# Causal attention with 48 product rows per head, even and odd heads in separate partition halves

### Which function is being tuned?

```python
scores = jnp.einsum('bqhd,bkhd->bhqk', q, k) * HEAD_DIM ** (-0.5)
scores = jnp.where(mask[None, None], -jnp.inf, scores)
w = jax.nn.softmax(scores, axis=-1)
return jnp.einsum('bhqk,bkhd->bqhd', w, v)
```

### What does the change do?

- The stacks have 48 product rows per head. The even heads of a group lie from partition 0, the odd ones from partition 64, so `qs` and `ks` are half as long, and a matmul contracts 48 or 51 rows instead of 125 or 128.
- In the global groups the list of "a" units alternates even and odd heads; score steps issue the masks of a pair first and then its two products, one in each half. Windowed score steps put even heads into one bank and odd heads into the other.
- Each stack load is split in two, one for each half: 24 loads a group instead of 12. The row maximum comes in two loads instead of one.
- `ks` gets its three rows of ones by six DMAs in the setup stage, and the GpSimd fills of both stacks are gone from the first feed-forward stage. `va` is shared by both attention stages and filled once, by ScalarE in the setup stage, instead of by GpSimd at the start of each.

```diff
-ROW_MAX = P - 3
+HALF = P // 2
+ROW_MAX = NPROD * HD
+ROW_END = ROW_MAX + 3
@@ setup
+            sp.wait_ge(ones_set, 1)
+            for half in range(2):
+                at = HALF * half + ROW_MAX
+                for r in range(RING):
+                    sp.dma_start(g.ks[at:at + 3, r, :, :], g.ones[:, :, :]).then_inc(g.ones_rows, 16)
+        @block.scalar
+        def _(act):
+            act.wait_ge(blank_set, 1)
+            act.copy(g.va[:, :, :, HD + 1:VW], g.blank[:, 0:1].unsqueeze(2).unsqueeze(3).to_broadcast([P, NT, H, VW - HD - 1])).then_inc(g.va_set, 1)
+            act.copy(g.va[:, :, :, HD:HD + 1], g.blank[:, 1:2].unsqueeze(2).unsqueeze(3).to_broadcast([P, NT, H, 1])).then_inc(g.va_set, 1)
...
+            pool.memset(g.ones[:, :, :], 1.0).then_inc(ones_set, 1)
@@ causal_attention
-                return [("win", gi, i, h) for i in range(TB) for h in (0, 2)] + [("turn", gi)]
-            return [("max", gi, h, q, c) for h in range(GH) for q in range(TB) for c in range(q // 4 + 1)] + [("turn", gi)]
+                return [("win", gi, i, odd) for i in range(TB) for odd in (0, 1)] + [("turn", gi)]
+            return [("max", gi, 2 * pair + odd, q, c) for pair in range(GH // 2) for q in range(TB) for c in range(q // 4 + 1)
+                    for odd in (0, 1)] + [("turn", gi)]
...
-                        src = scratch[b, w, part, GH * HD * gr:GH * HD * gr + GH * HD, :].rearrange("(h d) s -> d h s", d=HD)
-                        sp.dma_start(dst[HD * c:HD * c + HD, r, :, :], src).then_inc(stacked[r], 16)
+                        src = scratch[b, w, part, GH * HD * gr:GH * HD * gr + GH * HD, :].rearrange("(h o d) s -> o d h s", o=2, d=HD)
+                        for odd in range(2):
+                            at = HALF * odd + HD * c
+                            sp.dma_start(dst[at:at + HD, r, :, :], src[odd]).then_inc(stacked[r], 16)
...
-            pool.memset(va[:, :, :, HD + 1:VW], 0.0).then_inc(va_set, 1)
-            pool.memset(va[:, :, :, HD:HD + 1], 1.0).then_inc(va_set, 1)
-            pool.wait_ge(va_set, 2)
...
+                    w = 2 * P + (2 * WINDOW if i else 0)
+                    for odd in range(2):
+                        mm(ps[:, bank + odd, 0:w], g.ident16[:, :], g.win_kq[:, 0:w], True, True)
+                    for h in range(GH // 2):
+                        for odd in range(2):
+                            rows = rows_of(odd, ROW_END)
+                            last = mm(ps[:, bank + odd, P * h:P * h + P], ks[rows, r, h, P * i:P * i + P], qs[rows, r, h, P * i:P * i + P],
+                                      False, True, skip_group_check=True)
...
+                    diag = kb >= 4 * c
+                    if diag:
+                        for j in range(2):
+                            mm(ps[:, bank + j, off:off + P], g.ident16[:, :], g.mask_kq[:, :], True, True)
                     for j in range(2):
-                        last = mm(ps[:, bank + j, off:BANK], ks[0:P, r, h, P * kb:P * kb + P], qs[0:P, r, h, q0:BANK * c + BANK],
+                        rows = rows_of(j, ROW_END)
+                        last = mm(ps[:, bank + j, off:BANK], ks[rows, r, pair, P * kb:P * kb + P], qs[rows, r, pair, q0:BANK * c + BANK],
                                   not diag, True, skip_group_check=True)
```

More of the change, by code:

```diff
@@ L34 @@
 MASKED = -1e30
-BF16_ONES = float(np.array([0x3F803F80], np.uint32).view(np.float32)[0])
 Q_PARTS = (0, 0, 1, 1, 0, 2)
@@ L94, in setup @@
         base_set, ident_ready, masks_set = sem("base_set"), sem("ident_ready"), sem("masks_set")
-        cast = sem("cast")
+        cast, blank_set, ones_set = sem("cast"), sem("blank_set"), sem("ones_set")
+        g.ones_rows, g.va_set = sem("ones_rows"), sem("va_set")
         x_loaded = [sem(f"x_loaded{c}") for c in range(NC)]
@@ L106, in _ @@
                 sp.dma_start(w[:, :], inp["L0_attn_a_" + name]).then_inc(g.loaded, 16)
+            sp.wait_ge(ones_set, 1)
[8 more added lines that the diff above has]
+            act.copy(g.va[:, :, :, HD:HD + 1], g.blank[:, 1:2].unsqueeze(2).unsqueeze(3).to_broadcast([P, NT, H, 1])).then_inc(g.va_set, 1)
         @block.gpsimd
         def _(pool):
+            pool.memset(g.blank[:, 0:1], 0.0)
+            pool.memset(g.blank[:, 1:2], 1.0).then_inc(blank_set, 1)
             pool.memset(g.ident[:, :], 0.0).then_inc(base_set, 1)
@@ L116, in _ @@
                 pool.memset(m[:, :], 0.0).then_inc(base_set, 1)
-            for m in (g.win_qk, g.win_kq, g.win_prev):
-                pool.memset(m[:, :, :], 0.0).then_inc(base_set, 1)
-            pool.wait_ge(base_set, 10)
+            pool.memset(g.win_qk[:, :, :], 0.0).then_inc(base_set, 1)
+            pool.memset(g.win_kq[:, :], 0.0).then_inc(base_set, 1)
+            pool.wait_ge(base_set, 9)
             pool.affine_select(out=g.ident[:, :], in_=g.ident[:, :], compare_op=ALU.not_equal, fill=1.0, base=0,
                                pattern=[[-1, P]], channel_multiplier=1).then_inc(ident_ready, 1)
+            win_cur = g.win_kq[:, 0:2 * P].rearrange("p (h q) -> p h q", h=2)
+            win_prev = g.win_kq[:, 2 * P:2 * P + 2 * WINDOW].rearrange("p (h q) -> p h q", h=2)
             sel = [(g.head_mask[:, :], ALU.is_ge, 0.0, 0, [[-HD, H]], 1),
@@ L136, in _ @@
                    (g.win_qk[:, :, :], ALU.is_ge, MASKED, 0, [[0, 2], [1, P + WINDOW]], -1),
-                   (g.win_kq[:, :, :], ALU.is_ge, MASKED, 0, [[0, 4], [1, P]], -1),
-                   (g.win_kq[:, :, :], ALU.is_ge, MASKED, WINDOW, [[0, 4], [-1, P]], 1),
-                   (g.win_prev[:, :, :], ALU.is_ge, MASKED, WINDOW - P, [[0, 4], [-1, WINDOW]], 1)]
+                   (win_cur, ALU.is_ge, MASKED, 0, [[0, 2], [1, P]], -1),
+                   (win_cur, ALU.is_ge, MASKED, WINDOW, [[0, 2], [-1, P]], 1),
+                   (win_prev, ALU.is_ge, MASKED, WINDOW - P, [[0, 2], [-1, WINDOW]], 1)]
             for k, (t, op, fill, base, pattern, cm) in enumerate(sel):
@@ L496, in _, with expert_ffn @@
             tile_stats.finish(dve)
-def expert_ffn(nc, g, inp, name, fill_stacks=False):
+def expert_ffn(nc, g, inp, name):
     with ExitStack() as ctx:
@@ L512, in expert_ffn @@
         w_small, w1_loaded, w2_loaded = s("w_small"), s("w1_loaded"), s("w2_loaded")
-        attended, xa_ready, stacks_set = s("attended"), s("xa_ready"), s("stacks_set")
+        attended, xa_ready = s("attended"), s("xa_ready")
         up, h_ready, down, y_ready = s("up"), s("h_ready"), s("down"), s("y_ready")
@@ L620, in _ @@
         def _(pool):
[L621 to L630, removed]
             for e in range(NE):
@@ L650, in causal_attention @@
         rest = t("rest", [P, 2, BANK])
-        va = t("va", [P, NT, H, VW])
-        qs, ks = g.qs, g.ks
+        va, qs, ks = g.va, g.qs, g.ks
         pt_own = t("pt", [P, PTS - 4, 2 * BANK])
@@ L665, in causal_attention @@
         stored = [s(f"stored{b}") for b in range(B)]
-        v_ready, va_set = s("v_ready"), s("va_set")
+        v_ready = s("v_ready")
         stacked = [s(f"stacked{r}") for r in range(RING)]
@@ L780, in causal_attention @@
         win_keys = lambda i: (P * i - WINDOW if i else 0, P * i + P)
+        rows_of = lambda h, k: slice(HALF * (h % 2), HALF * (h % 2) + k)
+        n_stack = 16 * 4 * NPROD
         jobs = [(w, b, half) for b in range(B) for half in range(2) for w in range(2)]
@@ L826, in _ @@
                 if gi:
-                    pool.wait_ge(max_stacked, 16 * gi)
+                    pool.wait_ge(max_stacked, 32 * gi)
                 pool.dma_start(scratch_max[gi].rearrange("r p q -> p r q"), np3[:, gi % 2, :, :]).then_inc(max_stored, 16)
                 pool.wait_ge(max_stored, 16 * gi + 16)
-                pool.dma_start(qs[ROW_MAX:P, gi % RING, :, :], scratch_max[gi].rearrange("r (h i) q -> r h (i q)", h=GH)).then_inc(max_stacked, 16)
-            pool.wait_ge(max_stacked, 16 * len(groups))
+                by_head = scratch_max[gi].rearrange("r (h o i) q -> o r h (i q)", o=2, i=TB)
+                for odd in range(2):
+                    at = HALF * odd + ROW_MAX
+                    pool.dma_start(qs[at:at + 3, gi % RING, :, :], by_head[odd]).then_inc(max_stacked, 16)
+            pool.wait_ge(max_stacked, 32 * len(groups))
         @block.tensor
@@ L836, in _ @@
             mm = lambda o, l, r, a=True, z=True, **k: pe.matmul(o, l, r, start=a, stop=z, **k)
+            if windowed:
+                pe.wait_ge(g.ones_rows, 16 * 2 * RING)
+                pe.wait_ge(g.va_set, 2)
             for j, (w, b, half) in enumerate(jobs):
@@ L850, in _ @@
             pe.wait_ge(v_ready, NC)
-            pe.wait_ge(va_set, 2)
             def a_unit(u, unit):
@@ L860, in a_unit @@
                     r = gi % RING
-                    pe.wait_ge(stacked[r], 16 * 2 * NPROD * (gi // RING + 1))
+                    pe.wait_ge(stacked[r], n_stack * (gi // RING + 1))
                     n = min(BANK, P * (q + 1) - BANK * c)
@@ L865, in a_unit @@
```

(54 more changed lines are left out.)

### What did one profiled run look like?

The page is one execution under the profiler, slowest core; times in us unless marked ns, Lnnn a source line. Parts: engine busy times, 40 slices in busy tenths (PEclk is TensorE's granted clock), DMA queues, the critical chain, the costliest instruction groups (busy, mean ns, idle before and its releaser), DMA issues. The chain is left out here.

```text
span 1348.8 us, 23352 instructions
## 1 busy us (share of the span) xinstructions
PE 1117.9 (83%) x8339; PEld 796.9 (59%) x8339; DVE 862.2 (64%) x2942; ACT 585.0 (43%) x917; POOL 119.3 (9%) x125
## 2 busy tenths in 40 slices
PE   4881965898895953999999567999999958999997
PEld 2571733555553832899999532444444337999996
DVE  7889375846728366555565579777887354655653
ACT  2340541272261432554544130666556745555541
POOL 4335030000000100000000210000000000000000
PEclk9995977999996987899999878999999987999999
DMA  2003014122104020000000041011101000000001
GB/s 73 1 4 126 0 43 123 27 39 40 26 3 129 1 63 1 1 1 1 1 1 1 1 131 35 21 26 30 20 17 20 2 1 1 1 1 1 1 1 32
DMA packets 34684, 35.40 MB, mean 26 GB/s; under 512 B 3425, under 2 KB 25822, under 8 KB 34526
## 3 DMA queue, kind: packets, MB, share of 16 engines
q1 hardware_dynamic: 33550, 33.14, 9.7%
q0 software_dynamic: 1024, 0.79, 0.2%
HBM read 26.18 MB, written 7.73 MB: 25 GB/s over the span
## 5 line engine op out<-in xcount | busy, mean ns | idle before, releaser
L1476 DVE SCALAR_TENSOR_TENSOR r_z<-ps,r_comb,r_z 128x128 f32<-128x128 f32 x512 | 160.0, 342 | 182.8 <-issue 164.4
L1259 PEld LDWEIGHTS ps<-e_w,r_ht 128*128 128x128 f32 x2048 | 250.0, 193 | 11.8
L1259 PE MATMUL ps<-e_w,r_ht 128*128 128x128 f32 x2048 | 250.5, 276 | 0.0
L1037 DVE TENSOR_REDUCE cb_mx<-ps 128x1 f32<-128x512 f32 (+3 forms) x384 | 191.8, 552 | 40.6 <-PE ps L836 38.5
L1259 PE MATMUL ps<-r_xs,e_w 128*128 128x512 f32 x768 | 216.5, 419 | 0.0
L1346 ACT ACTIVATE r_ht<-ps 128x1024 f32<-128x1024 f32 x128 | 129.8, 1024 | 183.6 <-PE ps L1259 181.8
L836 PE MATMUL ps<-ks,qs 125*128 125x512 bf16 (+4 forms) x672 | 175.9, 312 | 3.1 <-DVE cb_mx L1037 1.2
L1259 PEld LDWEIGHTS ps<-r_xs,e_w 128*128 128x128 f32 x768 | 139.0, 194 | 24.8
L836 PE MATMUL ps<-qs,ks 128*128 128x128 bf16 (+4 forms) x840 | 149.9, 274 | 0.3 <-ACT xt L1001 0.2
L1001 ACT ACTIVATE cb_pt<-ps 128x1024 f32<-128x1024 f32 (+2 forms) x64 | 51.9, 811 | 91.0 <-PE ps L836 90.9
L836 PEld LDWEIGHTS ps<-ks,qs 125*128 125x128 bf16 x672 | 66.7, 101 | 41.6 <-DVE cb_mx L1037 13.4
(11 more groups left out here) (326 smaller groups left out, 1741.9 us busy)
## 6 DMA issues: line engine op xcount, KB each, us to landing
f_w<-in_L_ffn_w SPq DMA_DIRECT2D x16, 512.0 KB, 6.6
qs<-scratch SPq DMA_DIRECT2D x96, 64.0 KB
ks<-scratch SPq DMA_DIRECT2D x96, 64.0 KB
scratch<-ab_mixed SPq DMA_DIRECT2D x8, 384.0 KB, 3.5
scratch<-cb_mixed SPq DMA_DIRECT2D x8, 384.0 KB, 3.6
x<-n_L_attn_a_hidden_states SPq DMA_DIRECT2D x4, 256.0 KB, 3.9
la_raw<-in_L_ffn_w SPq DMA_DIRECT2D x1, 1024.0 KB, 9.5
out<-x SPq DMA_DIRECT2D x4, 256.0 KB, 2.9
```

Source lines behind the costliest of these rows:

```text
L1037: dve.tensor_reduce(mx[:, gi % 2, c, h, q:q + 1], ps[:, bank, 0:n], AX.X, ALU.max).then_inc(a_used, 1)
L1259: mm = lambda o, l, r, a=True, z=True: pe.matmul(o, l, r, start=a, stop=z)
L1476: dve.scalar_tensor_tensor(z[:, ti, :], ps[:, 4 + k % 2, P * i:P * i + P], comb[:, n % 2, i, e // EG, e % EG:e % EG + 1], z[:, ti, :], ALU ...
```

### What were the times without the change?

| what | value |
| --- | --- |
| median of 3 runs | 1351.05 us (1350.59 to 1351.77) |
| span of the profiled execution | 1348.8 us |
| TensorE (PE) busy in the span | 1117.9 us, 83% |
| VectorE (DVE) busy in the span | 862.2 us, 64% |
| ScalarE (ACT) busy in the span | 585.0 us, 43% |
| 880 to 920 us (stage cb): PE, DVE, ACT busy | 37.13, 31.56, 24.93 of 40 us, granted clock 1.00 |
| 300 to 330 us (stage ab): PE, DVE, ACT busy | 24.12, 17.99, 10.07 of 30 us, granted clock 0.94 |
| 800 to 840 us (start of cb): PE, DVE busy | 27.27, 35.57 of 40 us, granted clock 0.82 |

### What was predicted before the run?

It took VectorE's row maxima and TensorE's stream to bound the attention stages; -18 and -9 us from pairs, +3 setup, +4 stack loads and +1 early windowed groups gave -19 us, 1332 us, between 1312 and 1350.

### Faster or slower?

Slower: a run takes 13.1% more time than it did.

The changed kernel takes 1531.16 us (median of 4 runs, 1523.44 to 1551.82) against 1350.82 us before (4 runs of each). The ratio is 1.131, with a 95% interval of 1.127 to 1.136: 13% slower. The run of 1551.82 us was a slow execution, with a lower granted clock than the other three, and the ratio leaves it out. The profiled execution has a span of 1523.5 us, against 1348.8 us.

What follows compares the result with a forecast made beforehand.

Steps and rivals of the forecast that it cites:

- the two products of a score step, in separate halves, can stream together: Attention score steps: paired 512-column products, 0.21 us each, overlap; pairing gives back 3.8 us a group, about 31 us over eight all-global groups.
- the pairs take 18 us from the all-global stage and 9 us from the windowed one: Attention stages: of about 31 and 13 us of freed TensorE stream, 18 and 9 us shorten the stages, limited by VectorE's waits.
- those gain nothing: Maxima units of the attention stages: full-height masks stay between most of them and VectorE paces them, so no gain counted.
- its unfavourable case: Attention stages and setup: halves do not overlap, later loads remain, clock lower where TensorE waits; 1360 us; slower by over 0.2%: 0.11.
- the setup stage gets 3 us longer: Setup stage, ending at 10.39 us: SyncE waits for GpSimd's last fill and issues six more DMAs, about 3 us added.
- 24 loads a group instead of 12 cost 2 us in each stage, and 1 us more in the early groups: Attention stack loads: 24 issues at 0.34 us, 4 us more a group; 2 us lost per stage, 1 us in early windowed groups.
- the removed fills ran on an idle GpSimd and give nothing: GpSimd fills removed by the change: they ran while GpSimd was idle, so no gain was counted.

### Why was the prediction wrong?

**The cause.** The change made the products half as high and left the masks, which alternate with them, at full height. At each change between the two the array stops for about 0.1 us: from the start of a 128-column mask to the start of its product it was 0.06 us before and is 0.16 us after. With the height of the products put back to 125 or 128 rows and all else of the change kept, the kernel took 1326.3 us instead of 1531.2 us. With the masks cut to the 64 rows of one half, so that half of each is left out, and the products left as in the change, it took 1338.1 us. Equal heights, of either kind, take the loss against the kernel before away; unequal heights bring it back also with full-height products (1433.0 us, from 1326.3 us). The Trainium skill, "TensorEngine Tiling (Array Packing)", section "Key Properties", says that switching the tiling mode, rather than only the tile, drains TensorE. The trace agrees, and shows the price, 0.1 us a switch.

The price stood in the trace before the change as well. The mix jobs lie in column quarters of the array (128*32 in the rows), so the array changes its arrangement there too. In the kernel before, a 128-column product of the all-global stage is followed by another full-size matmul after 0.06 us and by a mix job only after 0.15 us (904.08 to 904.23). The data type is not the reason: float32 matmuls of full size follow such a product after 0.06 us, as in these rows of the kernel before:

```profile
1092.95 0.22 PE L836 MATMUL ps<-qs,ks 128*128 128x128 bf16 x1
1093.00 0.44 PE L836 MATMUL ps<-c_wo,cb_att 128*128 128x128 f32 x2
```

**How it adds up.** A group of the all-global stage has 32 diagonal maxima units and 16 diagonal score steps, each with two changes: 96 a group, 768 in eight groups, an estimated 77 us at 0.1 us each. When half-height masks were put beside full-height products, the clock stayed at 0.93 and the stage grew by 56.2 us (299.9 to 356.1); where the rest of the estimate went was not measured. In the changed kernel it is 425.0 us, 68.9 us more, although pairs run at once there; the clock is 0.66 instead of 0.93, and at the lower level the same columns take twice as long (a 320-column mask 0.27 us at 215.98 us and 0.13 us at 303.28 us, both in the trace before). The two parts do not simply add: with everything at half height, and so without these stops, the stage took 294.0 us at a clock of 0.85, and the stops then made it 131.0 us longer. The stops are what turns the change into a loss, and the lower clock that came with them about doubles it.

**Why the clock fell.** This is only partly settled. It was lower in every kernel with fewer rows, also without a new stop: products of 77 and 80 rows had 0.90 instead of 0.98 in the all-global stage (0.94 against 0.95 in the windowed one is hardly a difference), and half-height products and masks had 0.85 in the all-global stage and 0.66 in the windowed one. With the stops, full-height products and half-height masks had 0.93 and 0.82, and the change has 0.66 and 0.62. Each of these figures comes from one trace. Which property of the half-height work the chip responds to was not separated.

**Point by point.**

- That the two products of a score step, in separate halves, can stream together: right. A pair of 512-column products took 0.32 us with its stop and 0.23 us without one (half-height masks), against 0.42 us in turn.
- That the pairs take 18 us from the all-global stage and 9 us from the windowed one: this is the step that failed. They were 126.5 us and 74.9 us longer. The prediction saw that a full-height mask stands between most maxima units and only concluded that those gain nothing. It took two heights in one stream to be free and never priced the change between them. It had a lower clock only in its unfavourable case, as a result of TensorE waiting; in fact TensorE was busy 408.86 of 425.0 us.
- The gain itself was also put too high. With masks and products all at half height, so without the stops, the all-global stage took 294.0 us against 299.9 us with all at full height, and the windowed stage 214.5 against 193.5 us: 5.9 us less and 21.0 us more, from one run. In the all-global stage VectorE's row maxima still waited 34.9 us for TensorE (39.3 us at full height), while TensorE's wait for them grew from 61.8 to 95.8 us: much of the freed stream became waiting. In the windowed stage the clock was 0.66 against 0.95.
- That the setup stage gets 3 us longer: 4.9 us. The step was right, the size was low, since six issues took 4.27 us.
- That 24 loads a group instead of 12 cost 2 us in each stage, and 1 us more in the early groups: not seen at the start of the stages. The first stack was waited for 2.78 us instead of 4.07 us in the all-global stage and 3.48 us instead of 4.32 us in the windowed one. Before, the all-global stage began 10.8 us after the first issue of a load (792.35 to 803.19 us), of which the issues took 4; after, it began 9.9 us behind it (843.23 to 853.15 us), of which the issues took 8. So twice the issues did not make the stack later; what set the time is open. For the early groups the changed kernel, slow as it is, cannot tell. With full-height products, TensorE waited 11.4 us in all for stack loads in the windowed stage, against 9.5 us before.
- That the removed fills ran on an idle GpSimd and give nothing: wrong. While GpSimd filled the stacks in the first feed-forward stage of the kernel before, VectorE stood still at the head of the norm:

```profile
99.65 5.21 POOL L627 MEMSET qs<- 32x6144 f32 x1 [5.62 <-POOLq L266]
104.92 5.21 POOL L629 MEMSET qs<- 64x6144 f32 x1
110.19 5.21 POOL L627 MEMSET ks<- 32x6144 f32 x1
```

```profile
99.69 5.20 DVE L232 TENSOR_SCALAR f_ln_var<-stream_mv 128x16 f32<-128x16 f32 x1 [0.33 <-PEq L266]
104.93 5.23 DVE L162 TENSOR_SCALAR f_ln_tmp<-f_ln_var 128x16 int32<-128x16 int32 x1
...
110.22 5.21 DVE L164 TENSOR_SCALAR f_ln_rstd<-f_ln_tmp 128x16 int32<-128x16 int32 x1
115.47 0.18 DVE L165 TENSOR_TENSOR f_ln_tmp<-f_ln_rstd 128x16 f32<-128x16 f32 x1
```

  An operation on 16 elements takes 0.17 us when GpSimd is quiet (105.28 us in the trace after), and here each TENSOR_SCALAR ends with a fill. The TENSOR_TENSOR behind them took 0.18 us although a fourth fill, of 5.21 us, had begun at 115.46 us. In the kernel with full-height products the fills took 5.22 and 2.69 us, and the operations held by them 5.21 and 2.59 us. From the first operation of VectorE in this feed-forward stage to GpSimd's first addition to x it is 55.7 us before and 37.4 us after. With the fill of the value tensor, which held VectorE's first operation of the windowed attention stage for 5.46 us before (the stretch between the two attention stages is 6.3 us shorter as well), the removed fills account, by estimate, for most of the 26.7 us that the kernel won outside the two stages, net of 4.9 us of setup. The Trainium skill, "SBUF — State Buffer", section "Who interferes with whom", says of the port pair that VectorE and GpSimd share that, when VectorE runs in a mode that uses both of its ports, whoever issues first has the pair for the whole instruction and the other is blocked. The trace agrees in the blocking, with 5.2 us for an operation of 0.17 us; it does not show VectorE's mode.

### What carries over to other kernels?

Before packing two low matmuls into halves of the array, look at what stands between them: here a full-height matmul in the same stream costs two stops of 0.1 us, and a pair of 128 to 512 columns wins no more than an estimated 0.05 to 0.2 us. The price can be read beforehand wherever the kernel already changes the arrangement, as between products and mix jobs here. Bring all neighbours to the same height, or group them so that the changes are few, and read the granted clock of the stage afterwards. Even then the packing may not pay: with everything at half height this kernel took 1338.1 us, and with everything at full height 1326.3 us. And a fill on an idle GpSimd is not free when VectorE has small operations at the head of a stage: look for operations of 0.2 us that last as long as the fill.

### What did the runs show of the hardware?

- The stop between heights is about 0.1 us at either clock: at the lower level a 320-column mask took 0.38 us to the next start in the changed kernel, where the same mask took 0.27 us at that level before the change.

```profile
298.71 0.45 PE L848 MATMUL ps<-win_qk,ident 128*128 128x320 bf16 x1
299.09 0.45 PE L848 MATMUL ps<-ks,qs 48*128 48x160 bf16 x2
```

- A change between the full array and its column quarters has a like price: 0.15 instead of 0.06 us behind a 128-column product in the kernel before.
- A busy TensorE can be granted the lower clock nearly all the time: with products of 48 and 51 rows from partition 0, not packed, and full-height masks between them, the kernel took 1792.1 us at a clock of 0.51 and 0.52 in the two stages, with TensorE busy 578.40 of 589.7 us. How much of the added time is stops, and how much clock, was not separated.
- A lower clock need not make a stage longer: with half-height products and masks the all-global stage ran at 0.85 and took 294.0 us, against 298.5 us at 0.98 before. Pairs run at once there and TensorE waited 95.8 us for VectorE's row maxima, so it had time to spare.
